# A shorter tridiagonalisation step, with its two broadcast rows made by TensorE transposes

## The diff under test

The reflection step is rewritten. The dots are taken ahead of the product with A, and they are with the last u, a and the last column of A. VectorE makes the correction of A a by one three-term sum with the kept columns u, u and a second one (`M2`); the norm and u1 are inverted in one operation of two columns; u is written twice by one operation. `P1` is now made by ScalarE, and `mcol` by GpSimd. The free copy of the column, made by ScalarE, is gone, and so is GpSimd's `rowpick` product: the half diagonal comes from a one-column matmul, and the rows of u and m are made by transposes of the broadcast columns. The signs of the updates change with it, and constants that are no longer used are dropped.

```diff
      BN_SHIFTED, Z_SQUARED, Z_INV_NORM, LOW_END, BELOW, CHOSEN, LAMBDA, SMALLEST, MINUS_LAMBDA,
      FIRST_SIGN, FIRST_HEAVIER, HEAVIER_SIGN, SIGN, COLUMNS) = range(23)
-    (HALF_SIGN, INV_S, SIGNED_HALF_S, NORM_GUESS, DCOL, FREE_A_INV_S, INV_U1, ONE, Q, P1, V_INV_S, SPARE, C1, V1, V_COL) = range(15)
-    FREE_A, COLUMN_A, UNIT, ZERO, U_HAT, A_COLUMN = range(6)
+    (HALF_SIGN, INV_S, SIGNED_HALF_S, INV_ROOT, ROOT, DCOL, INV_U1, INV_NORM, P1, UV_S, V_COL, HALF_GAP, GAP_PART,
+     CHANGE) = range(14)
+    M2, U_BESIDE, U_HAT, COLUMN_A, A_COLUMN, UNIT, ZERO = range(7)
     ctx = ExitStack()
     with ctx:
...
@@ -424,6 +419,7 @@
             dve.wait_ge(corner_done, 1)
             step(dve.tensor_scalar(Db[:, 0:1], bank[3][0:N, 0:1], 2.0, None, ALU.mult))
+            dve.tensor_scalar(refl[0:last, A_COLUMN, last - 2:last - 1], A[0:last, last - 1:last], -1.0, None, ALU.mult).then_inc(acol_ready, 1)
             def reflect(k, n):
...
@@ -431,83 +427,61 @@
                 c, r = n - 1, n - 1
-                zcol, dots, proj, corner = bank[0][0:n, 0:1], bank[1][0:n, 0:5], bank[2][0:n, 0:3], bank[6][0:r, c:n]
-                am, ulast, mlast = refl[0:r, FREE_A, c:n], refl[0:n, U_HAT, c:n], mcol[0:n, :]
-                sign, inv_s, signed_half_s, norm_guess, dcol, am_inv_s, inv_u1, q, p1, v_inv_s, c1, v1, vcol = (
-                    reflect_cols[0:n, i:i + 1] for i in (HALF_SIGN, INV_S, SIGNED_HALF_S, NORM_GUESS, DCOL, FREE_A_INV_S, INV_U1, Q,
-                                                         P1, V_INV_S, C1, V1, V_COL))
-                pre, half_gap = pair_scratch[0:n, :], cweight[0:r, 3:4]
+                dots, pairs, s_ = bank[1][0:n, 0:3], bank[1][0:n, 3:5], bank[1][0:n, 1:2]
+                zcol, proj, half_diagonal = bank[0][0:n, 0:1], bank[2][0:n, 0:2], bank[3][0:r, 0:1]
+                (sign, inv_s, signed_half_s, inv_root, root, dcol, inv_u1, inv_norm, p1, uv_s, vcol, half_gap, gap_part,
+                 change) = (reflect_cols[0:n, i:i + 1] for i in range(CHANGE + 1))
+                pre, am = pair_scratch[0:n, :], refl[0:r, COLUMN_A, n - 1:n]
                 dve.wait_ge(dots_done, k + 1)
-                dve.reciprocal(inv_s, dots[:, 0:1]).then_inc(inv_s_ready, 1)
-                step(dve.tensor_scalar(sign, dots[:, 1:2], 0.0, 0.5, ALU.is_ge, ALU.subtract))
+                dve.reciprocal(inv_s, s_).then_inc(inv_s_ready, 1)
+                step(dve.tensor_scalar(sign, pairs[:, 0:1], 0.0, 0.5, ALU.is_ge, ALU.subtract))
                 signed = here()
                 if k:
-                    dve.wait_ge(nm_ready, k)
-                    step(ttr(scratch[0:n, 0:5], dots, cweight[0:n, :], c1))
-                    dve.wait_ge(z_done, k + 1)
-                    step(stt(v1, mlast, dots[:, 3:4], zcol, ALU.mult, ALU.add))
-                    corrected = here()
-                else:
-                    dve.wait_ge(z_done, k + 1)
-                    dve.tensor_copy(vcol, zcol).then_inc(v_ready, 1)
+                    dve.wait_ge(dve_steps, mark['second', k - 1])
+                step(ttr(scratch[0:n, 0:3], refl[0:n, M2:U_HAT + 1, n - 1], dots, change))
+                changed = here()
                 dve.wait_ge(dve_steps, signed)
-                step(dve.tensor_tensor(signed_half_s, dots[:, 0:1], sign, op=ALU.mult))
+                step(dve.tensor_tensor(signed_half_s, s_, sign, op=ALU.mult))
                 scaled = here()
-                if k >= SMALL:
-                    dve.wait_ge(inv_norm_ready, k + 1)
-                    step(dve.reciprocal(norm_guess, inv_norm[0:n, :]))
-                if k:
-                    dve.wait_ge(dve_steps, corrected)
-                    stt(vcol, ulast, c1, v1, ALU.mult, ALU.add).then_inc(v_ready, 1)
-                if k < SMALL:
-                    dve.wait_ge(inv_norm_ready, k + 1)
-                    step(dve.reciprocal(norm_guess, inv_norm[0:n, :]))
+                dve.wait_ge(root_ready, k + 1)
+                step(dve.reciprocal(root, inv_root))
+                dve.wait_ge(z_done, k + 1)
+                dve.wait_ge(dve_steps, changed)
+                dve.tensor_tensor(vcol, change, zcol, op=ALU.add).then_inc(v_ready, 1)
                 dve.wait_ge(dve_steps, scaled)
-                step(stt(pre, inv_norm[0:n, 0:1].broadcast_to([n, 2]), signed_half_s, dots[:, 1:3], ALU.mult, ALU.add))
-                rooted = here()
-                dve.wait_ge(v_ready, k + 1)
-                step(dve.tensor_tensor(v_inv_s, vcol, inv_s, op=ALU.mult))
-                dve.wait_ge(am_ready, k + 1)
-                step(dve.tensor_tensor(am_inv_s[0:r], am, inv_s[0:r], op=ALU.mult))
-                dve.wait_ge(dve_steps, rooted)
-                step(stt(u1_norm[0:n, k, :], norm_guess.broadcast_to([n, 2]), sign, pre, ALU.mult, ALU.add))
+                step(stt(pre, inv_root.broadcast_to([n, 2]), signed_half_s, pairs, ALU.mult, ALU.add))
                 dve.wait_ge(dve_steps, here())
-                step(dve.reciprocal(inv_u1, u1_norm[0:n, k, 0:1]))
-                inverted = here()
-                step(stt(p1[0:r], v_inv_s[0:r], u1_norm[0:r, k, 1:2], deltaI[0:r, r - 1:r], ALU.mult, ALU.add))
-                dve.wait_ge(dve_steps, inverted)
-                if k < SMALL:
-                    dve.tensor_tensor(refl[0:r, U_HAT, r - 1:r], am, inv_u1[0:r], op=ALU.mult).then_inc(u_ready, 1)
+                step(stt(u1_norm[0:n, k, :], root.broadcast_to([n, 2]), sign, pre, ALU.mult, ALU.add))
+                dve.wait_ge(dve_steps, here())
+                dve.reciprocal(reflect_cols[0:n, INV_U1:INV_NORM + 1], u1_norm[0:n, k, :]).then_inc(inv_u1_ready, 1)
                 dve.wait_ge(proj_done, k + 1)
-                step(ttr(pair_scratch[0:r, :], proj[0:r, 0:3:2], reflect_cols[0:r, INV_U1:ONE + 1], q[0:r]))
-                projected = here()
-                if k >= SMALL:
-                    dve.tensor_tensor(refl[0:r, U_HAT, r - 1:r], am, inv_u1[0:r], op=ALU.mult).then_inc(u_ready, 1)
-                dve.wait_ge(acol_ready, k + 1)
-                step(dve.tensor_tensor(Db[0:n, k + 1:k + 2], proj[:, 1:2], inv_s, op=ALU.mult))
-                dve.wait_ge(dve_steps, projected)
-                stt(refl[0:r, COLUMN_A, r - 1:r], am_inv_s[0:r], q[0:r], p1[0:r], ALU.mult, ALU.subtract).then_inc(a_ready, 1)
+                dve.wait_ge(inv_s_ready, k + 1)
+                step(dve.tensor_tensor(Db[0:n, k + 1:k + 2], proj[:, 0:1], inv_s, op=ALU.mult))
+                measured = here()
+                dve.wait_ge(inv_u1_ready, k + 1)
+                dve.tensor_tensor(refl[0:r, U_BESIDE:U_HAT + 1, r - 1], am.broadcast_to([r, 2]), inv_u1[0:r].broadcast_to([r, 2]),
+                                  op=ALU.mult).then_inc(u_ready, 1)
+                dve.wait_ge(dve_steps, measured)
+                step(stt(uv_s, inv_norm, proj[:, 1:2], Db[0:n, k + 1:k + 2], ALU.mult, ALU.add))
+                dve.wait_ge(p1_ready, k + 1)
+                dve.wait_ge(u_ready, k + 1)
+                dve.wait_ge(dve_steps, here())
+                stt(refl[0:r, COLUMN_A, r - 1:r], refl[0:r, U_HAT, r - 1:r], uv_s[0:r], p1[0:r], ALU.mult, ALU.subtract).then_inc(a_ready, 1)
+                dve.wait_ge(old_diagonal_done, k + 1)
+                step(stt(half_gap[0:r], Db[0:r, k + 1:k + 2], 0.5, half_diagonal, ALU.mult, ALU.add))
+                halved = here()
                 dve.wait_ge(a_ready, k + 2)
-                step(dve.tensor_tensor(dcol[0:r], refl[0:r, COLUMN_A, r - 1:r], refl[0:r, A_COLUMN, r - 1:r], op=ALU.subtract))
-                dve.wait_ge(urow_done, k + 1)
-                step(stt(half_gap, Db[0:r, k + 1:k + 2], -0.5, corner, ALU.mult, ALU.add))
+                step(dve.tensor_tensor(dcol[0:r], refl[0:r, COLUMN_A, r - 1:r], refl[0:r, A_COLUMN, r - 1:r], op=ALU.add))
+                dve.wait_ge(dve_steps, halved)
+                step(dve.tensor_tensor(gap_part[0:r], refl[0:r, U_HAT, r - 1:r], half_gap[0:r], op=ALU.mult))
+                mark['parts', k] = here()
                 dve.wait_ge(dve_steps, here())
-                stt(mcol[0:r, :], refl[0:r, U_HAT, r - 1:r], half_gap, dcol[0:r], ALU.mult, ALU.add).then_inc(nm_ready, 1)
+                step(stt(refl[0:r, M2, r - 1:r], gap_part[0:r], -2.0, dcol[0:r], ALU.mult, ALU.add))
+                mark['second', k] = here()
             for k in range(STEPS):
                 reflect(k, N - 1 - k)
...
@@ -965,18 +937,17 @@
             for k in range(STEPS + 1):
                 n = N - 1 - k
                 if k:
+                    pool.wait_ge(dve_steps, mark['parts', k - 1])
+                    pool.tensor_tensor(out=mcol[0:n, :], in0=reflect_cols[0:n, GAP_PART:GAP_PART + 1],
+                                       in1=reflect_cols[0:n, DCOL:DCOL + 1], op=ALU.subtract).then_inc(nm_ready, 1)
                     pool.wait_ge(urow_outer_ready, k)
-                    pool.tensor_tensor(out=A1[0:n, 0:n], in0=urow_outer[0:n, 0:n], in1=A[0:n, 0:n], op=ALU.add).then_inc(A1_ready, 1)
```

(77 more changed lines are left out.)

## The computation

```python
degv = A.sum(axis=0) + A.sum(axis=1) - jnp.diagonal(A)
dinv = degv ** (-0.5)
Ln = dinv[:, None] * (jnp.diag(degv) - A) * dinv[None, :]
_, U = jnp.linalg.eigh(Ln)                    # 120 x 120, float32
h = relu(layernorm(x))                        # x: 128 x 120 x 512
agg = einsum('vn,bvd->bnd', U, h)
x1 = relu(agg @ W1 + b1) @ W2 + b2
...                                           # g, theta, phi, softmax attention, wo, batch norm -> z
x = x + einsum('nv,bvd->bnd', U, z) + z
h = relu(layernorm(x))
return x + einsum('bnf,nm->bmf', h, support * kernel) + bias
```

## The kernel as it stood

| | before |
|---|---|
| median of 3 runs | 677.01 us (675.35 to 677.08) |
| the profiled execution's own time | 677.02 us |
| its span (slowest core; cores 672.1 to 675.3) | 675.3 us |
| VectorE busy | 574.7 us, 85% |
| TensorE busy, weight loads | 420.6 us, 62%; 342.0 us, 51% |
| ScalarE busy, GpSimd busy | 278.1 us, 41%; 216.9 us, 32% |
| chain that ended last, by engine | VectorE 59%, TensorE 28%, issue 6%, GpSimd 4%, ScalarE 3% |

### Its profile

The page is one execution under the profiler, slowest core; times in us unless marked ns, Lnnn a source line. Parts: engine busy times, 40 slices in busy tenths (PEclk is TensorE's granted clock), DMA queues, the critical chain, the costliest instruction groups (busy, mean ns, idle before and its releaser), DMA issues.

```text
span 675.3 us, 11583 instructions; the slowest of 8 cores (672.1 to 675.3 us)
## 1 busy us (share of the span) xinstructions
PE 420.6 (62%) x2454; PEld 342.0 (51%) x2454; DVE 574.7 (85%) x4039; ACT 278.1 (41%) x942; POOL 216.9 (32%) x715
## 2 busy tenths in 40 slices
PE   1777767666665544443327677363025899999993
PEld 1666555555444433322117666252013688888872
DVE  2888888888888899999999898999983788999982
ACT  1333333333333333333338665022000568777773
POOL 6333333333333333333333521001000124444443
PEclk9999999999999999999999657555555999999997
DMA  5900000000000000000000000000000000111112
GB/s 102 199 2 0 1 1 1 0 2 1 1 0 2 1 2 2 0 1 3 0 1 0 1 2 0 0 1 1 0 0 1 0 2 16 30 30 30 31 36 68
DMA packets 7109, 9.75 MB, mean 14 GB/s; under 512 B 2317, under 2 KB 2949, under 8 KB 7039
## 3 DMA queue, kind: packets, MB, share of 16 engines
q1 hardware_dynamic: 7039, 9.01, 5.9%
HBM read 5.07 MB, written 3.93 MB: 13 GB/s over the span
## 4 chain that ended last, share of the span: by engine, by line
DVE 59%; PE 28%; issue 6%; POOL 4%; ACT 3%; POOLq 0%; DVEq 0%; ACTq 0%
PE bank L1212 14%; DVE reflect_cols L383 8%; DVE inv_pivots L575 7%; DVE Qt L579 5%; PE bank L1217 4%; PE bank L1218 3%; PE bank L1219 3%; DVE u_norm L383 2%; DVE mcol L383 2%; DVE reflect_cols L442 2%; DVE pair_scratch L383 2%; DVE piv L660 2%; DVE inv_piv L656 2%; DVE reflect_cols L476 2%; DVE cweight L383 2%
## 5 line engine op out<-in xcount | busy, mean ns | idle before, releaser
L1212 PE MATMUL bank<-rowpick,refl 119*118 119x119 f32 (+58 forms) x236 | 50.7, 311 | 81.9 <-DVE refl L496 53.3
L969 POOL TENSOR_TENSOR A<-urow_outer,A 118x118 f32<-118x118 f32 (+58 forms) x118 | 36.8, 312 | 179.3 <-ACT urow_outer L1045 179.3
L1055 ACT ACTIVATE refl<-refl 118x1 f32<-118x1 f32 (+58 forms) x118 | 23.9, 203 | 147.5 <-DVE refl L383 147.5
L1212 PEld LDWEIGHTS bank<-rowpick,refl 119*118 119x118 f32 (+58 forms) x236 | 32.5, 189 | 88.9 <-POOL rowpick L977 88.2
L1212 PE MATMUL bank<-refl,reflect_cols 119*119 119x3 f32 (+58 forms) x236 | 43.0, 251 | 34.5 <-DVE reflect_cols L383 34.1
L1212 PE MATMUL bank<-ident,mcol 118*118 118x118 f32 (+58 forms) x236 | 53.5, 322 | 13.9 <-DVE mcol L383 11.1
L575 DVE RECIPROCAL inv_pivots<-Qt 120x14 f32<-120x14 f32 x354 | 60.6, 213 | 0.3
L1212 PEld LDWEIGHTS bank<-refl,reflect_cols 119*119 119x119 f32 (+58 forms) x236 | 32.6, 193 | 55.8 <-DVE reflect_cols L383 55.3
L579 DVE TENSOR_TENSOR Qt<-Dl,inv_pivots 120x14 f32<-120x14 f32 x354 | 48.9, 174 | 0.0
L1045 ACT ACTIVATE urow_outer<-bank,mcol 118x118 f32<-118x118 f32 (+58 forms) x118 | 35.0, 297 | 30.2 <-DVE mcol L383 30.2
L1212 PEld LDWEIGHTS bank<-ident,mcol 118*118 118x118 f32 (+58 forms) x236 | 32.2, 190 | 23.3 <-DVE mcol L383 20.0
(11 more groups left out here) (426 smaller groups left out, 1493.2 us busy)
## 6 DMA issues: line engine op xcount, KB each, us to landing
x_all<-in_x_dram SPq DMA_DIRECT2D x4, 960.0 KB, 17.2
out_dram<-o SPq DMA_DIRECT2D x16, 240.0 KB, 2.4
w_s<-in_L_gnn_W_dram SPq DMA_DIRECT2D x2, 256.0 KB
b_s<-in_L_gnn_b_dram SPq DMA_DIRECT2D x1, 240.0 KB
wo_s<-in_L_gnn_wo_w_dram SPq DMA_DIRECT2D x1, 60.0 KB
gwb<-in_L_gnn_g_w_dram SPq DMA_DIRECT2D x1, 60.0 KB
phb<-in_L_gnn_ph_w_dram SPq DMA_DIRECT2D x1, 60.0 KB
thb<-in_L_gnn_th_w_dram SPq DMA_DIRECT2D x1, 60.0 KB
```

The source lines that it names most:

```text
L969: pool.tensor_tensor(out=A1[0:n, 0:n], in0=urow_outer[0:n, 0:n], in1=A[0:n, 0:n], op=ALU.add).then_inc(A1_ready, 1)
L1055: act.activation(refl[0:n - 1, FREE_A, n - 1:n], refl[0:n - 1, COLUMN_A, n - 1:n], ACT.Copy).then_inc(am_ready, 1)
L1212: return te.matmul(dst, lhsT, rhs, start=True, stop=True)
```

## Forecast, written ahead of the run

One VectorE-TensorE-VectorE chain, run 118 times, was taken to bound the kernel; at width 75 its parts, 2.03 and 0.81 us, shorten to about 2.40. A mean 0.31 us a step takes 36 off 677: 641 us, 625 to 658.

## Measured

The edit saved 3.7% of the run time.

| | before | after |
|---|---|---|
| median | 676.86 us | 651.64 us (651.6 to 651.77) |
| ratio to before, 95% interval | | 0.9632 (0.9616 to 0.9649) |
| span of the profiled execution | 675.3 us | 649.9 us |
| from the first reciprocal to the end of the 118 steps | 16.35 to 337.20: 320.9 us | 15.51 to 311.59: 296.1 us |

A forecast was written before the change was run, and what follows sets the result against it.

The forecast's parts named there:

- one chain, VectorE, TensorE, VectorE: Around the change: VectorE makes the next column, TensorE its dots, VectorE goes on from the reciprocal; 2.84 us at width 75.
- wide steps: Steps wider than the narrow ones: forecast to fall by 0.3 to 0.4 us, width 75 from 2.84 to about 2.40.
- From the column to the reciprocal: End of the column's write to the next reciprocal, 0.81 us at width 75: forecast to gain 0.15 to 0.25 us.
- the dots' lead: In TensorE's order the dots go ahead of the product with A: forecast to give 0.15 to 0.25 us back.
- from the reciprocal to the end of the next column's write: Mostly VectorE issuing in order: some three fewer instructions take 2.03 us to 1.75 at width 75.
- Narrow steps: At width 17 a step falls from 2.27 to about 2.13 us, as only the dots' lead is won.
- the forecast mean of 0.31: Mean gain per step in us over all 118 steps, forecast to take 36 us off 677.
- TensorE's queue: New diagonal matmul and transposed u row ahead of the dots: about 0.85 us, ending near 2.35, level with VectorE's chain.
- The way to slower: With mcol on GpSimd, a ring becomes the longest path: step 2.9 us, kernel about 684 us; slower given 0.04.
- The ring through GpSimd's `mcol`: GpSimd, ScalarE, GpSimd, TensorE, VectorE, GpSimd: about 2.3 us at width 75, 2.9 if waiting adds 0.6.
- A ring that seemed gapless at 3.11 us: Kernel before, mcol through both two-pass rows back to mcol: claimed to set the pace above about width 90.

## Review

### Why the prediction was right in its direction and too high in its gain

**The main cause.** The kernel became 25.2 us faster (676.86 to 651.64) mostly because TensorE takes the five-column dots before the product with A. With only that order changed, the kernel before took 658.72 us, 18.2 us less; with only that order put back, the changed kernel took 674.91 us, 23.3 us more. VectorE's next reciprocal needs the dots and not the product. With the order put back, the stretch from the column to that reciprocal grew by 0.34 us a step on widths above 85, by 0.23 on 85 to 56, by 0.12 on 55 to 21, and not at all below. The rest of the rewritten step is worth 7.1 us net on top of the order (658.72 to 651.64) and 1.9 us without it (676.85 to 674.91): added to the order, it wins about 14 us ahead of the reciprocal of u1 and 26 behind the start of the next column, and loses about 32 between the two.

**Where the chain runs, and that it shortens: right.** The forecast was one chain, VectorE, TensorE, VectorE, 118 times over, and a gain inside it alone. 24.8 of the 25.4 us between the two profiled spans came out of it. On wide steps 0.3 to 0.4 us was forecast (and 0.44 at width 75, which does not fit that), and widths 117 to 86 gained 0.41 us on average, 85 to 56 gained 0.31. That these agree is partly luck: at width 75 the step gained 0.32 us, but 0.01 where 0.28 was forecast and 0.31 where 0.15 to 0.25 was.

**From the column to the reciprocal: right, and under-sized.** The forecast gave 0.15 to 0.25 us back to the dots' lead. At width 75 this stretch, from the end of the column's write, fell from 0.81 to 0.50 us. Summed over all steps it is the largest gain, 34 us counted from the start of the write. Besides the order, the last operation ahead of the reciprocal also leaves VectorE sooner: at widths near 75 it starts 0.51 us behind the start of the column, where with the swap alone it was 0.63.

**The step that failed: from the reciprocal to the end of the next column's write.** It was to fall from 2.03 to about 1.75 us at width 75, since this stretch was taken for VectorE issuing in order and about three instructions were to go. Four went, and the stretch stayed: 2.02 us. By the rows, what sets it is results that wait for one another, not the number of instructions. Its first part did fall, from 1.30 to 1.08 us as far as the reciprocal of u1, and the column's write from 0.31 to 0.22. The part between, from that reciprocal to the start of the column, grew from 0.42 to 0.72 us, where the forecast sum leaves 0.45; over all steps this gave back 27 us. In it `uv_s`, the factor of u in the next column, starts 0.28 us behind the reciprocal, takes 0.31 and is followed by the column 0.13 us later. The traces and runs show three things:

- P1, the other term of the next column, went to ScalarE, and the forecast gave it no time. It takes 0.39 us, where the square root takes 0.20, and starts 0.10 us after its input is done. The Trainium skill's page "ScalarE: Activation LUTs" (section "What ACT_TABLE_LOAD costs") says that each per-partition pointer operand adds about 93 ns to an operation of about 186; this case's rows agree, 0.20 with none, 0.29 with the scale column, 0.39 with scale and bias. On steps of width 30 and less P1 is the last to come. With P1 as a copy with a scale and no bias (0.29 us) widths 20 to 3 gained 0.06 us a step and the kernel 1.4 us; then `uv_s` is last.
- The column's instruction waits for three semaphores. With P1 made on VectorE, taking them down to one, with the same operations in the same order, took 665.66 us down to 653.85. In the changed kernel itself, three waits down to two gave 1.9 us (649.75): 0.03 us a step on wide steps, and nothing on narrow ones, where P1 is last. I had counted no time for waits at all.
- `uv_s` itself hangs on one more result in a row, the new diagonal element. At width 75 it takes 0.31 us and ends 0.02 us after GpSimd's subtraction that it runs beside (136.99), while at width 14 it takes 0.20. But this collision is not new: in the kernel before it was the column's own write that took 0.31 us there and ended at 155.44, 0.02 us after GpSimd's (155.42). It moved by one operation, and no run took it away.

The two changes that a run tried in the changed kernel, the cheaper P1 and one wait fewer, gave 1.4 and 1.9 us of the 27. So most of the 27 us is not shown by a run; by the rows it lies on the way through `uv_s` to the column, and how it divides there stays open.

**Narrow steps: wrong.** 2.27 to 2.13 us was forecast for width 17, with only the dots' lead to be won. It came to 2.28. Widths 20 to 3 went from 2.24 to 2.30 us on average, and 55 to 21 gained 0.11. On the narrowest the dots' lead is worth nothing, because VectorE reaches the reciprocal last either way, and the longer way to the column is all that is left. All 53 steps below width 56 together gained 2.8 us (35 times 0.11 less 18 times 0.06), where the forecast mean of 0.31 stands for 16; the 62 wider ones gained 22, where it stands for 19. Against that mean, the 10.6 us between the forecast 641 us and 651.64 lie in the steps below width 56.

**TensorE's queue and the transposes: mis-weighed, without harm.** The new one-column matmul and the u row were to fill the queue until 2.35 us after the reciprocal, level with the chain. At width 75 they are done at 2.01 us (135.34 to 137.35), and the column's write at 2.02. The forecast also took 478 ns for a full-width row product in two passes; that is the mean of one pass, and the pair is busy for 0.7 us, so a transpose saves more than was counted. With both rows by two-pass matmuls again the kernel took 653.45 us, 1.8 us more: the transposes have little to do with the time, as the dots' first pass starts 0.05 us behind the column even then (at width 75).

**The way to slower did not come about.** The ring through GpSimd's `mcol` stays shorter than the step, by little: at width 75 the half diagonal is there at 137.16, and the VectorE operation that reads it starts at 137.27, in its turn behind the column; at width 114 the two are 0.07 us apart.

### What to carry to other kernels

Where two results of an in-order engine are needed at different times, issue the one that is needed sooner first; this swap of two lines was worth 18 to 23 us of 677, more than all the rest of a rewritten step. Moving an operation off the busy engine pays only if the operation and its hand-over are shorter than what they run beside: price it on its new engine with its own operands. On the last instruction of a chain put as few waits as possible, for instance by counting an engine's own results on one counter. An instruction less shortens a chain only if its result was in the row that the end waits for. And price the shortened step at its narrowest size as well as at its widest.

### What the runs showed of the hardware

- An instruction of VectorE with one wait starts 0.03 to 0.04 us after the result that it waits for. The column's instruction, behind the instruction of VectorE just ahead of it, starts 0.13 to 0.14 us after that one's end with three waits and about 0.10 us with two; three waits down to one in 118 places made 11.8 us. When the late result is ScalarE's P1 instead, it starts 0.03 us after it even with three waits (width 14), so the delay is not a fixed price of a wait. The page "Perfetto Trace Analysis" of the Trainium skill, section "Identifying Dependency Chains", says that an instruction that waits for several engines may have further waits put ahead of it as instructions of their own. No row here shows such instructions, and with P1 on VectorE the delay was there with VectorE's own results alone.
- A single-column VectorE operation with two inputs in SBUF is drawn out beside GpSimd: `uv_s` took 0.20 us at width 14, 0.31 at width 75 and 0.38 at width 114, where it ended at 32.10 and GpSimd's subtraction at 32.08. On the steps looked at from width 114 down to 60 it ends 0.00 to 0.02 us after GpSimd's matrix operation. With P1 on VectorE ahead of it, P1 is drawn out instead (0.32 us at width 76) and `uv_s` takes 0.21. The Trainium skill's "GPSIMD Engine Reference" (section "Key points") names contention with VectorE instructions that have two SBUF inputs, and the trace agrees.
- A swap of two matmuls changed stretches that do not hold them: on widths above 85 the kernel before went from 0.65 to 0.47 us between the reciprocal of u1 and the start of the column. Most of that is the same collision in another place: the column's write itself went from 0.23 to 0.36 us on average, so to its end the gain is 0.04 us. A ring that seemed gapless at 3.11 us ran in 2.93. A chain read as tight from one trace is tight only for that alignment.
